# The low parts of the output weights: from one subtraction a pair on VectorE to four behind each sequence's transfers on GpSimd

**Trace summary.** One profiled execution on the slowest core, in us unless ns is written; L12 is line 12 of the kernel. 1 busy time (PEld: TensorE's weight loads), 2 busy tenths in 40 slices (PEclk: granted clock), 3 DMA queues, 4 the chain that ended last, 5 costly groups with the idle time before them and its releaser, 6 DMA issues.

```text
span 1435.3 us, 29943 instructions
## 1 busy us (share of the span) xinstructions
PE 1413.3 (98%) x8726; PEld 1247.7 (87%) x8726; DVE 1110.8 (77%) x2418; ACT 974.3 (68%) x2275; POOL 562.4 (39%) x567
## 2 busy tenths in 40 slices
PE   9999999998899999999999999999999999999999
PEld 6888888877799999999988999999998888888886
DVE  6898898859999999999999999999993522214753
ACT  5677777759988888888898888888884322213420
POOL 1677777744444444444443444444440000000000
PEclk9999999999999999999999999999999999999999
DMA  7334344589677777777899999877756343331001
GB/s 263 105 111 143 112 126 144 153 274 280 187 200 210 211 209 211 212 213 209 219 301 241 230 229 231 225 207 211 214 166 139 85 122 103 83 141 51 0 1 59
DMA packets 269726, 245.15 MB, mean 171 GB/s; under 512 B 38210, under 2 KB 237138, under 8 KB 266130
## 3 DMA queue, kind: packets, MB, share of 16 engines
q1 hardware_dynamic: 236946, 145.55, 36.5%
q0 software_dynamic: 30912, 88.45, 21.9%
q10 hardware_dynamic: 1728, 9.44, 1.7%
HBM read 210.33 MB, written 27.26 MB: 166 GB/s over the span
## 4 chain that ended last, share of the span: by engine, by line
PE 88%; DVE 7%; issue 2%; ACT 2%; DMA 1%; SPq 0%; ACTq 0%; POOL 0%; DVEq 0%; POOLq 0%
PE o_ps L808 14%; PE pt_ps L788 7%; PE mm L743 5%; PE mm L747 5%; PE mm L744 5%; PE sc L777 4%; PE sc L779 4%; PE sc L778 4%; PE out_ps L828 4%; PE out_ps L830 4%; PE out_ps L829 4%; PE bank L907 3%; PE bank L903 3%; PE bank L899 3%; PE tn L759 2%
## 5 line engine op out<-in xcount | busy, mean ns | idle before, releaser
L1848 POOL DMA_INDIRECT vc<-in_vcache,vrow x256 | 267.2, 1044 | 382.4 <-PE o_ps L808 323.3
L808 PEld LDWEIGHTS o_ps<-pT,vc 128*128 128x128 f32 x2048 | 267.3, 191 | 22.9 <-ACT pT L1141 2.2
L808 PE MATMUL o_ps<-pT,vc 128*128 128x128 f32 x2048 | 270.5, 275 | 0.6 <-ACT pT L1141 0.6
L1105 ACT ACTIVATE probs<-probs,rows 128x544 f32<-128x544 f32 x256 | 192.0, 750 | 35.7 <-DVE rows L1409 35.7
L1409 DVE CUSTOM_DVE_ANT_0 probs<-sc,mask 128x544 f32<-128x544 f32 x256 | 184.7, 721 | 30.4 <-PE sc L779 29.0
L1141 ACT COPY pT<-pt_ps 128x512 f32<-128x512 f32 x256 | 149.7, 585 | 64.9 <-PE pt_ps L788 64.7
L1438 DVE TENSOR_TENSOR kl<-kc,k_hi 128x544 fp32r<-128x544 f32 x256 | 184.4, 720 | 3.7 <-ACT k_hi L1120 3.7
L777 PE MATMUL sc<-k_hi,q_lo 128*128 128x256 f32 (+1 forms) x512 | 168.2, 328 | 12.8 <-DVE kl L1438 12.4
L1120 ACT CAST k_hi<-kc 128x544 fp32r<-128x544 f32 x256 | 163.1, 637 | 0.0
L743 PE MATMUL mm<-w_hi,xt_lo 128*128 128x512 f32 x384 | 158.0, 412 | 1.6 <-ACT w_hi L1063 1.5
L1827 POOL TENSOR_TENSOR rstd<-var,halfs 128x4 f32<-128x4 f32 x80 | 117.0, 1462 | 97.6 <-DVE var L1368 97.6
(11 more groups left out here) (198 smaller groups left out, 3097.6 us busy)
## 6 DMA issues: line engine op xcount, KB each, us to landing
kc<-in_kcache SPq DMA_DIRECT2D x1024, 64.0 KB
q_d<-stage SPq DMA_DIRECT2D x64, 256.0 KB, 2.4
q<-q_d POOLq DMA_DIRECT2D x64, 256.0 KB
w_raw<-in_wqkv SPq DMA_DIRECT2D x11, 1024.0 KB, 6.0
wo_raw<-in_wo ACTq DMA_DIRECT2D x8, 1024.0 KB, 7.4
w_f<-in_w_gu SPq DMA_DIRECT2D x11, 512.0 KB, 3.8
b_gu<-in_b_gu SPq DMA_DIRECT2D x32, 172.0 KB, 6.0
a_gu_raw<-b_gu SPq DMA_DIRECT2D x10, 512.0 KB, 5.3
```

The lines of the kernel that those rows point to most:

```text
L808: last = nc.tensor.matmul(o_ps[:, u % 2, g * P:(g + 1) * P], vc[u % 2][:, c, D * g:D * g + D], pT[:, n % 2, c * P:(c + 1) * P], start=(g = ...
L1105: nc.scalar.activation(probs[:, n % 2, 0:KEYS], probs[:, n % 2, 0:KEYS], ACT.Exp, bias=minv[:, n % 2:n % 2 + 1], scale=-1.0, accum_out=psu ...
L1848: nc.gpsimd.indirect_dma_start(out=vc[u % 2][:, i, :], out_offset=None, in_=t["vcache"], in_offset=bass.IndirectOffsetOnAxis(ap=vrow[:, u, ...
```

**Old kernel.**

- time, median of 3: 1438.11 us (1436.14 to 1440.64)
- profiled execution, its own time: 1437.2 us
- profiled execution, its span: 1435.3 us
- PE busy: 1413.3 us (98%)
- VectorE (DVE) busy: 1110.8 us (77%)
- ScalarE (ACT) busy: 974.3 us (68%)
- GpSimd (POOL) busy: 562.4 us (39%)
- chain that ended last: PE 88%, DVE 7%, issue 2%, ACT 2%, DMA 1%
- low parts of wo on VectorE: 32 instructions, median 684 ns, from 345.4 to 782.7 us

**Reference program.**

```python
x = x + _L0_cond_ref(x, Wq, Wk, Wv, Wo, ..., block_table, cache_seqlens)
# in it
scores = jnp.einsum('bqhd,bkhd->bhqk', q, k_all) * SCALE
scores = jnp.where(valid[:, None, None, :], scores, -1e+30)
probs = jax.nn.softmax(scores, axis=-1)
o = jnp.einsum('bhqk,bkhd->bqhd', probs, v_all).reshape(bsz, seqlen, HQ * D)
return jnp.einsum('bse,de->bsd', o, Wo)
```

**Change tried.**

`split_wo` moves from the VectorE program to the GpSimd program. GpSimd makes four heads in a row at the end of `load_unit(u)` for the fifth to the eighth unit of each half. The wait for the high part and the operation are unchanged. ScalarE keeps the high parts, one head a pair, in the same slots as before.

```diff
+def wo_heads_behind(u):
+    return range(HQH)[WO_GROUP * (u - 4):WO_GROUP * (u - 3)] if u >= 4 else range(0)

 # VectorE
-            def split_wo(half, h):
-                dve.wait_ge(wo_hi_made, HQH * half + h + 1)
-                nc.vector.tensor_tensor(wo_lo[:, h], wo_raw[:, h], wo_hi[:, h].bitcast(F32), ALU.subtract
-                                        ).then_inc(wo_lo_made, 1)
...
-                for half in range(HALVES):
-                    for h in range(HQH):
-                        if n == wo_split_slot(half, h):
-                            split_wo(half, h)

 # GpSimd
+            def split_wo(half, h):
+                pool.wait_ge(wo_hi_made, HQH * half + h + 1)
+                nc.gpsimd.tensor_tensor(wo_lo[:, h], wo_raw[:, h], wo_hi[:, h].bitcast(F32), ALU.subtract
+                                        ).then_inc(wo_lo_made, 1)
...
             wait_for_stores(0)
             for u in range(B):
                 load_unit(u)
+                for h in wo_heads_behind(u):
+                    split_wo(0, h)
             wait_for_stores(1)
             for u in range(B, UNITS):
                 load_unit(u)
+                for h in wo_heads_behind(u - B):
+                    split_wo(1, h)
```

**After the run.** The kernel now needs 2.5% more time.

| | before | after |
|---|---|---|
| time, median | 1439.26 us (4 runs) | 1474.43 us (1472.86 to 1475.32, 4 runs) |
| profiled execution, its own time / span | 1437.2 / 1435.3 us | 1474.48 / 1472.6 us |
| mean granted TensorE clock | 1.00 | 0.986 |
| VectorE busy | 1110.8 us | 1135.0 us |
| GpSimd busy | 562.4 us | 596.9 us |

The ratio of after to before is 1.0247, 95% interval 1.0234 to 1.026: slower by 35 us. VectorE has 32 instructions fewer and is busy for 24 us longer.

The account below looks back on a forecast made before the run. TensorE was taken to bound the run of pairs, VectorE only where wo is split, with ScalarE next after the change. 1.5 + 1.2 + 2.9 = 5.6 us off 1438.1 gives 1432.5 us, likely 1427.5 to 1438.0.

Parts of the forecast that it names:

- VectorE sets the pace only where wo is split: Run of pairs: TensorE limits it elsewhere; VectorE, 98% busy, where wo is split, costing at most 10.3 us.
- Taking 32 subtractions off VectorE gives 5.6 us, 1432.5 us, with ScalarE as the next limit: Stretches splitting wo: 22 us leave VectorE, ScalarE limits next at 98% busy, 1.5 + 1.2 + 2.9 us come back.
- GpSimd can take the work at 1.2 to 1.9 us a head: GpSimd's subtractions: 5 to 8 us for four heads, with gathers and issues near the 12 us a unit lasts.
- the sum: The forecast's calculation for the stretches splitting wo: 5.6 us come back, 1438.1 - 5.6 gives 1432.5 us.
- TensorE doesn't wait for the low parts: Output heads: low parts are ready six pairs, some 18 us, after GpSimd reaches them, well ahead of use.
- The way to end slower: Six to eight units: ScalarE and VectorE stand 2 us each, about 1446 us; slower by over 0.3% had chance 0.10.
- Its first half: Subtractions delay the next unit's query load one or two pairs, past ScalarE's splitting turn; both engines stand 2 us a unit.
- Its second half: In those six to eight units VectorE is also slowed by GpSimd's traffic beside it; included in about 1446 us.

**Why the prediction was wrong: GpSimd's subtractions stop VectorE.**

The main cause of the 35 us is that VectorE's instructions on SBUF stand still while GpSimd subtracts. A run of four subtractions of 128x512 takes GpSimd 4.9 us, and in each of the eight runs one VectorE instruction waits for the whole of it: a low part of the keys (kl) goes from 0.72 to 5.69 us, a mask from 0.48 to 5.39 us. That is 8 x 4.9 = 39 us in the one engine that sets the pace there. With the 32 subtractions replaced by GpSimd instructions on four values a partition, 1.1 us each at the same places, no mask or kl was stretched and the kernel took 1432.56 us instead of 1474.43: what GpSimd reads and writes there costs 42 us (41 by the ratios to the kernel before beside each), not its being occupied.

Point by point:

- *VectorE sets the pace only where wo is split.* Right: outside those stretches the trace is as before, 741 matmuls in 100 us.
- *Taking 32 subtractions off VectorE gives 5.6 us, 1432.5 us, with ScalarE as the next limit.* The size was about right for the removal alone: the kernel with four values took 4.7 us less than the 1437.30 us of the kernel before beside it (ratio 0.9963, 0.9951 to 0.9976). That its 1432.56 us are the predicted 1432.5 is luck. ScalarE was the limit in part of it: busy for 27.48 of 28 us from 345 us on and 19.29 of 20 from 373, but for 41.00 of 45 from 740, where TensorE was busier (42.86).
- *GpSimd can take the work at 1.2 to 1.9 us a head.* Right as a duration, 1.27 us. Wrong as a cost: the sum put it on GpSimd's account alone, at no price to VectorE. This is the step that failed. VectorE gave up 32 x 0.69 = 22 us of work and received 39 us of standing: against the gain of 5.6 us in the sum (4.7 measured) stood a loss of about 42.
- *TensorE doesn't wait for the low parts.* Right: no wait of TensorE is put down to GpSimd's wo_lo; it waits for VectorE's kl (12.5 us from 345 to 420 us) and for the probabilities (6.5 us).
- *The way to end slower: late query loads, VectorE slowed beside them, 1446 us.* The direction was named, with a size more than four times too small (8 us for 35). Its first half is wrong: the kernel in which GpSimd was occupied nearly as long on four values lost nothing by late loads. Its second half, VectorE slowed by GpSimd's traffic, was given no price of its own; it is the main cause, and a full stop, not a slowing.

The kernel before showed the collision already, in the projections and both ways round. At 75.9 us GpSimd's product of 256 columns takes 0.72 us and VectorE's w_lo (a low part) beside it 1.26 us instead of 0.68; at 156.0 us w_lo takes 0.68 and GpSimd's product 1.30. GpSimd's two records, and VectorE's:

```profile
75.92 0.72 POOL L1835 TENSOR_TENSOR rs<-tq,tab 128x256 f32<-128x256 f32 x1
...
155.97 1.30 POOL L1835 TENSOR_TENSOR rs<-tq,tab 128x256 f32<-128x256 f32 x1
```

```profile
75.94 1.26 DVE L1357 TENSOR_TENSOR w_lo<-w_raw,w_hi 128x512 fp32r<-128x512 f32 x1
...
155.99 0.68 DVE L1357 TENSOR_TENSOR w_lo<-w_raw,w_hi 128x512 fp32r<-128x512 f32 x1
```

Each time one engine's instruction takes 0.58 us longer, nearly the length of the other's. GpSimd's record starts 0.02 us ahead in both, so the records don't tell which engine goes first. The mean of 952 ns for GpSimd's product, from which the prediction took its range, is a mean of products of 0.72 us and of such waits. I read it as a slow engine, not as two engines in each other's way.

How the loss divides: with the same 32 subtractions made singly, one before each gather, the kernel took 1456.48 us, 24 us above the kernel with four values. VectorE stands for 34.8 us there, in stops of some 1.5 us at most, of which 24 show in the time. In runs of four it stands for 39.6 us, little more, and the time is 18 us longer still (16 by the ratios). A stop of 4.9 us outlasts what TensorE has ahead of it: TensorE waits for VectorE for 35.8 us from 300 to 1100 us of the execution, against 26.9 with single subtractions and 8.9 with four values. These waits and the longer standing overlap, and how the 18 us divide between them and the lower clock is not shown. The clock's own part is small. With independent matmuls in seven of the eight idles its mean was 0.998 instead of 0.986, and the time fell by 3.4 us, by the ratios by 1.4, which is not clear of noise; an estimate that counts back the 3.6 us for which VectorE waited behind five matmuls that fell beside the idle gives 5 to 7.

The page "SBUF — State Buffer" of the Trainium skill, section "SBUF: two separate sides", states that VectorE and GpSimd share one pair of ports under "an exclusive lock, not a bandwidth split", contended for by GpSimd and by VectorE instructions in a two-port mode or, where GpSimd reads SBUF, with two SBUF inputs. By that rule the stop is a full one, and the trace agrees: 5.69 us are about 0.72 and 4.92. The low parts of keys and values have two SBUF inputs and stopped, and the masked scores, with one input in PSUM, ran through, as the rule has it. The mask has one SBUF input and stopped as well; whether it runs in a two-port mode no run here shows. The Trainium skill's page has the lock last for one instruction; here VectorE got no turn in four, and the measurement decides.

**What to carry to other kernels.**

Before moving an elementwise operation from VectorE to GpSimd, look at what VectorE does on SBUF at that time: count the full duration on GpSimd against VectorE too (here 1.27 us for 0.69 saved), and move it only where VectorE idles or runs operations that the trace shows to pass, as the masked scores from PSUM did here. If it must stand beside a busy VectorE, don't put such instructions in a row (1474.43 us here, 1477.58 in a chain with DMA issues between them, 1456.48 with a gather between each two), as one VectorE instruction can then wait for them all. An instruction whose mean is well above its lowest duration in the trace may already be waiting for the other engine.

**What the runs showed of the hardware.**

- VectorE got no turn between four of GpSimd's subtractions in a row: 4.9 us, eight times of eight. With a DMA issue of 0.77 us between two subtractions and no gap it stood through both in six cases of eight (3.4 to 3.7 us), and in two it got its turn after 2.1 us, before the second. With a gather between them, which follows after 0.16 us, it went on at the end of the first; whether the gap or the kind of transfer makes the difference stays open. A mere DMA issue or gather doesn't stop it: in the kernel with four values no low part of the keys took over 752 ns.
- GpSimd's power of 128x4 values (1.1 us) doesn't stop VectorE, though GpSimd is busy nearly as long as with 128x512 subtracted (1.27 us).
- The stop reaches to slightly before the record of the subtraction. With a subtraction before each gather, a vown_lo (the low part of the new values) of 0.28 us recorded from 368.72 us on ended only with the subtraction recorded from 369.07 us. The kl of 5.69 us is recorded from 354.91 us, GpSimd's four subtractions from 355.09. What happens in these 0.2 to 0.3 us stays open.
- After TensorE's idles of 3.2 to 5.4 us its granted clock read 1.2 GHz for a while (0.50 of full speed from 360 to 365 us); in the kernel with a subtraction before each gather, whose longest wait of TensorE for VectorE was 1.6 us, it stayed at 2.4 GHz (mean 0.999).
